# A ring of eight mask tiles, output products spread over four steps, and an image read moved to another queue

## The chip, the cores and the metric

The program runs on one core of a Trainium2 chip. The metric is the device time of one execution in microseconds (us).

## What is computed

Two layers are applied to an image batch `x` of shape [2, 512, 64, 64]; only the first is touched here.

```
h = group_norm(x)                                   # 32 groups
xproj = h @ in_w + in_b                             # 512 -> 512 per pixel
f = gelu(layernorm(depthwise3x3(h)))
offset, mask = f @ off_w + off_b, softmax9(f @ mask_w + mask_b)   # 16 groups x 9 points
s[pixel, g] = sum over 9 points of mask * bilinear(xproj padded, pixel + grid + offset)
x = x + s @ out_w + out_b                           # the residual
x = x + layer1(group_norm(x))                       # four branches of convolutions, untouched
```

## The kernel before

Everything is done for one image, then for the other. The normalised image lies in `H`, 512 channels as four tiles of 128 partitions, with a border of one pixel. Three stages of an image matter here.

**The cell loop** goes over eight chunks of eight image rows. Each chunk makes the projection (stored to `proj_d` by SP) and, from offsets and masks, the weights of a 7 x 7 window around each pixel, accumulated by DVE in `cell_acc` (lines L1606 and L1611). When DVE is done with a chunk, SP stores `cell_acc` to `cell_d` with 28 transfers (`store_cells`, L432), and POOL then clears `cell_acc` for the next chunk (L675). In between POOL raises the variances of the next chunk to the power -0.5 (`inverse_root`, L655); DVE waits for that in `centre` (L1564). POOL is in order: what stands ahead of an `inverse_root` delays it.

**The end of the loop.** POOL clears the sampling ring `w_ring` (L679), SP and ACT load the first four mask tiles, and a barrier of all engines follows. The cells of chunk 7 are not yet stored at that point.

**Sampling** goes over eight units of an image: two halves `h` of 32 rows, each with four quarters `q` of 16 columns. A unit is eight steps `k`. A step multiplies 110 source pixels (five rows of 22, from `p_ring`) with a mask tile of weights (16 groups, L1194), accumulating in four PSUM banks. A mask tile comes in two blocks: SP loads block 0, ACT block 1, with one transfer per source row (five, or three for k = 7; L400). The ring has four slots, so tile k goes where tile k - 4 was, and waits in `slot_free` for the step that reads it. The sources come in two parts of four steps (`load_sources`, SP, L409).

At the end of a unit ACT copies the four banks to `s_buf` (L906). The next unit's first step waits for these copies; it begins each bank with a product of zeros (L1191). After step k = 1 of the next unit PE does the output products of the copied unit: four `project_sampled`, 32 matrix instructions (L1165), after each of which DVE adds the residual into `H` (L1653). The order on ACT is written out by hand, and decides much:

```python
def unit(h, q, first, done):
    for k in range(first, KSTEPS):
        slot_free(act, done, k, held)
        load_weights(act, h, q, k, 1)
    held(act, o_ps, done * CT + CT)
    for ct in range(CT):
        act.wait_ge(bank_done, done * CT + (ct + 1))
        act.activation(...)        # bank to s_buf, L906
```

So ACT issues no load of a unit before it has copied the unit ahead of it. SP's `unit_loads` has no copies. It waits for four steps of the unit ahead before source part 0, and for all of it (`bank_done`) before source part 1 and tile 4.

At the start of the sampling stage SP reads the first half of the plain image into `H` for the residual (four transfers, L567), then SP and ACT store the cells of chunk 7 (14 transfers each, L432), and only then come the loads of tiles 4 to 7 of the first unit. POOL reads the second half of the image at the same time (four transfers, L682). Later POOL stores the finished first half (`store_x1`, L443), and three quarters of the second half.

Of the kernel before, what the change touches and what calls it, by code (L numbers as in the profile page):

```python
# [68 lines left out]
W_TILE = 2 * KWIN * BLOCK * GROUPS  # L69
W_SLOTS = 4  # L70
MID = C // 2
# [103 lines left out]
def conv_preact_program(nc, x, chan, in_w, in_b, wom, bom, out_w, w31, wmain_o, w33_o, w1_o, wa_o,  # L175
                        bn, fuse, score, score_col, consts, out):
    with ExitStack() as ctx:
# [3 lines left out]
        def sem(name):  # L181
            return ctx.enter_context(nc.semaphore(name))
# [46 lines left out]
        def views(*shapes):  # L229

            at, made = 0, []
            for s in shapes:
                n = 1
                for d in s:
                    n *= d
                v = R[:, at:at + n]
                if len(s) > 1:
                    names = "abcdef"[:len(s)]
                    v = v.rearrange(f"p ({' '.join(names)}) -> p {' '.join(names)}",
                                    **{names[i]: s[i] for i in range(len(s))})  # L240
                made.append(v)
                at += n
            assert at <= REGION, at
            return made
# [33 lines left out]
        om_ps, om_ready, tent_done, exp_done, cell_ready = (sem(s) for s in ("om_ps", "om_ready", "tent_done", "exp_done", "cell_ready"))  # L278
        fill_out, w_zero = sem("fill_out"), sem("w_zero")
        cell_zero, diag_ready, rstd_ps = sem("cell_zero"), sem("diag_ready"), sem("rstd_ps")  # L280
# [39 lines left out]
        def after_far(per_step, count):  # L320
# [10 lines left out]


        (w_ring, p_ring, _, out_w_sb, s_buf) = views(
            [W_SLOTS, 2, KWIN, BLOCK * GROUPS], [KSTEPS, C], [13824], [CT, C], [CT, PX])
        assert W_SLOTS * W_TILE + KSTEPS * C == 15360
        (f_om, f_tx, f_ty, f_wt, f_tmp, f_x, f_col, f_out, f_pos) = views(
# [54 lines left out]
        def load_weights(eng, h, q, k, block):  # L391

            slot = k % W_SLOTS
            for r in range(source_rows(k)):
                lo, hi = rows_of(k, r)
                src = bass.AP(tensor=cell_d.tensor,
                              offset=h * (HALF * W_R) + q * (2 * BLOCK * W_X) + ((KROWS * k + r) * W_R + block * (BLOCK * W_X) + lo * W_I + (WIN - 1) * W_J),
                              ap=[[W_X - W_J, REACHED], [W_I, hi - lo], [1, BLOCK * GROUPS]])
                at = r * KCOLS + block * BLOCK
                eng.dma_start(w_ring[at:at + REACHED, slot, block, r + lo:r + hi, :], src).then_inc(w_in[slot], 16)  # L400

# [8 lines left out]

        def w_needed(done, k):

            slot = k % W_SLOTS
            per = 16 * (W_DMAS[slot] + W_DMAS[slot + W_SLOTS])
            return done * per + 16 * (W_DMAS[slot] + (W_DMAS[k] if k >= W_SLOTS else 0))

        def slot_free(eng, done, k, wait):

            if k >= W_SLOTS:
                wait(eng, step_done, done * (KSTEPS - 1) + (k - W_SLOTS + 1))  # L420
            elif k == W_SLOTS - 1:
                wait(eng, bank_done, done * CT)
            else:
                wait(eng, step_done, done * (KSTEPS - 1) + (k + W_SLOTS + 1 - (KSTEPS - 1)))

# [31 lines left out]
        def _(sp):  # L457
# [49 lines left out]
            for n in range(IMAGES):  # L507
# [50 lines left out]
                sp.wait_ge(w_zero, n + 1)  # L558
                for k in range(W_SLOTS):
                    load_weights(sp, 0, 0, k, 0)  # L560
# [3 lines left out]


                for dst, src in zip(map_rows(0), image_rows(x[n], 0)):
                    sp.dma_start(dst, src).then_inc(res_x[0], 16)  # L567
                store_cells(sp, CHUNKS - 1, range(TILES // 2), cell_last)

                def unit_loads(h, q, first, done):  # L570
                    for k in range(first, KSTEPS):
                        if k == 0:
                            sp.wait_ge(step_done, done * (KSTEPS - 1) + (4 - (KSTEPS - 1)))
                            load_sources(sp, h, q, 0)
                        if k == 4 and first == 0:
# [5 lines left out]
                unit_loads(0, 0, W_SLOTS, n * UNITS_S)  # L581
                with sp.Fori(1, QUARTERS) as q:
# [61 lines left out]
        def _(pool):  # L644
# [16 lines left out]
            for n in range(IMAGES):  # L661
# [17 lines left out]
                pool.memset(w_ring, 0.0).then_inc(w_zero, 1)  # L679
# [81 lines left out]
        def _(act):  # L761
# [54 lines left out]
            for n in range(IMAGES):  # L816
# [74 lines left out]
                act.wait_ge(w_zero, n + 1)  # L891
                for k in range(W_SLOTS):
# [16 lines left out]
                unit(0, 0, W_SLOTS, n * UNITS_S)  # L909
                with act.Fori(1, QUARTERS) as q:  # L910
# [89 lines left out]
        def _(pe):  # L1000
# [95 lines left out]
            for n in range(IMAGES):  # L1096
# [82 lines left out]
                def sample(done, first):  # L1179

                    for k in range(KSTEPS):
                        pe.wait_ge(w_in[k % W_SLOTS], w_needed(done, k))
# [4 lines left out]
                        tile = w_ring[0:rows, k % W_SLOTS].rearrange("p b r (q g) -> p b (r q) g", g=GROUPS)  # L1187
                        for ct in range(CT):
                            if k == 0:
                                pe.wait_ge(s_ready, done * CT + (ct + 1))  # L1190
                                pe.matmul(ps[:, ct, :], zero_column, finite_row, start=True, stop=False)  # L1191
                            for j in range(4):
                                g = ct * 4 + j
                                ins = pe.matmul(ps[j * GC:(j + 1) * GC, ct, :].rearrange("p (b f) -> p b f", b=2)[:, :, lo * BLOCK:hi * BLOCK],  # L1194
                                                p_ring[0:rows, k, g * GC:(g + 1) * GC], tile[:, :, at * BLOCK:(at + hi - lo) * BLOCK, g],
                                                start=False, stop=(k == KSTEPS - 1))
                            if k == KSTEPS - 1:
                                ins.then_inc(bank_done, 1)
                        if k < KSTEPS - 1:
# [144 lines left out]
        def _(dve):  # L1344
# [183 lines left out]
            for n in range(IMAGES):  # L1528
# [482 lines left out]
```

## Time and profile before

| | us |
|---|---|
| median of three runs | 2828.34 |
| the runs | 2825.21 to 2828.7 |
| the profiled execution | 2829.22 |
| its span, first to last instruction | 2827.4 |

The page of the profile lists the busy time of each engine over the whole span. PE is the matrix engine, PEld its weight loads, SPq and ACTq the instruction queues of SP and ACT, where DMA issues are seen. The granted clock (PEclk) is a share of the full 2.4 GHz; 0.50 is 1.2 GHz. A bracket behind a row of the timeline gives the engine's idle time ahead of it, and what ended that.

### The profile page before, as it was taken

The page shows a single profiled execution, that of the slowest core. Times are in us where ns is not written, and L with a number is a line of the kernel's source. Part 1 is how long each engine was busy: PE and PEld are TensorE (multiplying, and loading weights), DVE is VectorE, ACT ScalarE, POOL GpSimd, SP SyncE. Part 2 cuts the span into 40 slices and gives each one's busy share as a digit, 9 for nine tenths or more (in the row PEclk, how much of TensorE's full clock was granted, in tenths as well). Part 3 has the DMA queues.
Part 4 walks back from the last instruction along what each step waited for, and adds up shares of the span by engine and source line. Part 5 has one row for each costly group of instructions (what it writes and reads, how often), then busy time and mean ns, then how long its engine had stood idle before and what let it go on. Part 6 is the DMA issues. An engine that isn't in the chain of part 4 may idle for free.

```text
span 2827.4 us, 31479 instructions
## 1 busy us (share of the span) xinstructions
PE 2148.5 (76%) x9514; PEld 1162.4 (41%) x9514; DVE 1620.1 (57%) x1950; ACT 569.9 (20%) x641; POOL 360.1 (13%) x311
## 2 busy tenths in 40 slices
PE   1779999994169686897975999999416868689797
PEld 1743433331024233386462343333103424338646
DVE  7537999998301012757283799999830101275725
ACT  0214334432000000200112433443200000020011
POOL 0020000012000001304013000001200000131402
PEclk9879999997578798899997999999757978899999
DMA  9241555545986866303151123333497686630301
GB/s 282 109 148 44 126 108 104 103 112 119 171 132 116 170 117 114 133 19 122 41 140 47 33 50 56 59 57 66 73 171 135 117 167 112 109 141 21 120 24 49
DMA packets 624222, 292.51 MB, mean 103 GB/s; under 512 B 466979, under 2 KB 572451, under 8 KB 620425
## 3 DMA queue, kind: packets, MB, share of 16 engines
q1 hardware_dynamic: 507065, 205.93, 33.9%
q0 software_dynamic: 16400, 57.16, 7.5%
q10 hardware_dynamic: 100672, 28.38, 6.8%
q8 instruction: 43, 0.70, 0.1%
q14 instruction: 42, 0.34, 0.0%
HBM read 190.83 MB, written 129.41 MB: 113 GB/s over the span
## 4 chain that ended last, share of the span: by engine, by line
PE 42%; DVE 21%; issue 11%; SPq 11%; DMA 8%; POOL 3%; ACTq 2%; ACT 1%; POOLq 0%; DVEq 0%
PE ps L1289 10%; SPq L432 9%; DVE R L1611 9%; PE ps L1165 8%; PE ps L1265 8%; PE ps L1194 7%; DMA R<-cell_d 4%; DVE R L1606 3%; PE ps L1110 2%; SPq L567 2%; ACTq L400 2%; DMA cell_d<-R 2%; POOL R L675 1%; DMA mid_d<-H 1%; DVE R L1565 1%
## 5 line engine op out<-in xcount | busy, mean ns | idle before, releaser
L1653 DVE SCALAR_TENSOR_TENSOR H<-ps,chan_sb,H 128x512 f32 x64 | 48.1, 752 | 674.8 <-PE ps L1165 674.8
L1289 PE MATMUL ps<-R 128*128 128x256 f32 x1728 | 380.1, 382 | 22.4 <-DVEq L1800 22.4
L1194 PE MATMUL ps<-R 110*32 110x176 f32 (+4 forms) x4096 | 276.3, 433 | 125.7 <-DMA R<-cell_d 125.7
L1289 PEld LDWEIGHTS ps<-R 128*128 128x128 f32 x1728 | 331.0, 192 | 72.6 <-DVEq L1800 23.6
L1110 PE MATMUL ps<-H,R 128*128 (+1 forms) x576 | 253.5, 599 | 33.8 <-POOL R L667 33.8
L1606 DVE TENSOR_TENSOR R<-R 128x1600 f32<-128x1600 f32 x144 | 261.1, 1822 | 27.0 <-POOL R L675 23.1
L1265 PE MATMUL ps<-H,R 128*128 x512 | 230.4, 612 | 53.7 <-issue 28.7
L1611 DVE TENSOR_TENSOR R<-R 128x1600 f32<-128x1600 f32 x144 | 261.8, 1818 | 0.5
L1149 PE MATMUL ps<-R 128*128 128x432 f32 x512 | 219.3, 593 | 55.6 <-ACT R L850 55.6
L1194 PEld LDWEIGHTS ps<-R 110*32 110x32 f32 (+1 forms) x4096 | 147.4, 135 | 267.0 <-DMA R<-cell_d 131.3
L1124 PE MATMUL ps<-R 128*128 128x512 f32 x512 | 245.9, 625 | 0.0
L1165 PE MATMUL ps<-R 128*128 128x512 f32 x512 | 231.9, 612 | 3.3 <-ACT R L906 3.3
L1191 PE MATMUL ps<-K,H 1*128 1x512 bf16 x64 | 38.5, 602 | 217.6 <-DVEq L380 110.7
L906 ACT ACTIVATE R<-ps 128x512 f32<-128x512 f32 x64 | 33.0, 603 | 790.7 <-PE ps L1194 790.7
L1110 PEld LDWEIGHTS ps<-H,R 128*128 128x128 f32 x576 | 110.3, 192 | 171.4 <-issue 171.4
L1149 PEld LDWEIGHTS ps<-R 128*128 128x128 f32 x512 | 108.7, 216 | 168.3 <-issue 99.4
L1265 PEld LDWEIGHTS ps<-H,R 128*128 128x128 f32 x512 | 99.2, 195 | 182.6 <-issue 182.6
L1548 DVE SCALAR_TENSOR_TENSOR R<-H,chan_sb,R 128x512 f32<-128x512 f32 x256 | 172.0, 747 | 0.0
L1124 PEld LDWEIGHTS ps<-R 128*128 128x128 f32 x512 | 102.6, 203 | 140.7 <-issue 140.5
L1165 PEld LDWEIGHTS ps<-R 128*128 128x128 f32 x512 | 99.7, 198 | 129.9 <-issue 126.2
L707 POOL DMA_INDIRECT out<-R,jobidx x64 | 77.6, 1213 | 439.6 <-DVEq L1868 361.9
L1789 DVE SCALAR_TENSOR_TENSOR R<-R 128x1056 f32<-128x1056 f32 (+2 forms) x96 | 71.7, 794 | 104.5 <-PE ps L1289 60.7
(192 smaller groups left out, 2140.4 us busy)
## 6 DMA issues: line engine op xcount, KB each, us to landing
cell_d<-zero_d SPq DMA_DIRECT2D x18, 1568.0 KB, 12.0
cell_d<-R SPq DMA_DIRECT2D x420, 56.0 KB, 3.1
R<-proj_d SPq DMA_DIRECT2D x128, 176.0 KB
R<-cell_d SPq DMA_DIRECT2D x416, 49.0 KB
R<-cell_d ACTq DMA_DIRECT2D x416, 49.0 KB
proj_d<-R SPq DMA_DIRECT2D x134, 128.0 KB, 2.2
H<-in_x SPq DMA_DIRECT2D x8, 2048.0 KB, 21.9
om_d<-R SPq DMA_DIRECT2D x16, 864.0 KB, 3.6
```

The lines of the kernel that those rows point to most:

```text
L432: eng.dma_start(dst, cell_acc[:, :, dy, k * GROUPS:(k + 1) * GROUPS]).then_inc(out_of, 16)
L707: pool.indirect_dma_start(out=out, out_offset=bass.IndirectOffsetOnAxis(ap=jobidx[:, slot, n:n + 1], axis=0), in_=rbuf[:, slot, :], in_off ...
L1110: ins = pe.matmul(ps[:, DW_BANKS[t], :], dwd[:, t, tap, :], H4[:, t, bass.ds(c * ROWS + tap // 3, ROWS), tap % 3:tap % 3 + SIDE], start=(t ...
L1124: pe.matmul(bank, hc[:, t, k * P:(k + 1) * P], in_w_sb[:, t, :], start=(t == 0), stop=False)
L1149: ins = pe.matmul(om_bank(k), y[:, t, k * P:(k + 1) * P], wom_sb[:, t, :], start=(t == 0), stop=(t == CT - 1))
L1165: ins = pe.matmul(ps[:, 4 + o, :], out_w_sb[:, t, o * P:(o + 1) * P], s_buf[:, t, :], start=(t == 0), stop=(t == CT - 1))
L1194: ins = pe.matmul(ps[j * GC:(j + 1) * GC, ct, :].rearrange("p (b f) -> p b f", b=2)[:, :, lo * BLOCK:hi * BLOCK], p_ring[0:rows, k, g * GC ...
L1265: ins = pe.matmul(ps[:, 2 * s + m, :], w, src[:, t, bass.ds(row + ky, ROWS), kx:kx + SIDE], start=(q == 0), stop=(q == len(ts) - 1))
L1289: ins = pe.matmul(ps[:, a % 4, half * QPX:(half + 1) * QPX], u[:, at:at + P], v[:, t, :, kx:kx + SIDE], start=(k == 0), stop=(k == 3 * til ...
L1548: ins = dve.scalar_tensor_tensor(out=dst, in0=src, scalar=w, in1=dst, op0=ALU.mult, op1=ALU.add)
L1606: chain.did(dve.tensor_tensor(prod[:, q % 2], tx, u, ALU.mult))
L1611: return dve.tensor_tensor(acc, acc, prod[:, q % 2], ALU.add)
```

## The change

- The ring has eight slots of one mask tile, each with its own semaphore. Four lie where the ring lay (`w_early`, cleared by POOL as before); four (`w_late`) lie over memory that the cell loop uses until its end, the last of them over `cell_acc`. After the barrier DVE clears slots 4 and 5, POOL slots 6 and 7; slot 7 waits until all 28 stores of chunk 7 have landed.
- A load of tile k now waits for step k of the unit ahead (tile 7: for its end).
- SP and ACT store the cells of chunk 7 after the loads of tiles 4 to 6, just ahead of tile 7.
- The output product o stands behind step 2 o (0, 2, 4, 6) in place of all four behind step 1.
- The first half of the image is read by POOL in the cell loop, after the clearing for chunk 5 and ahead of the `inverse_root` for chunk 6. The second half is still read by POOL in sampling, after slot 7 is cleared, one transfer at once and one more at the end of each of the first three units.

```diff
-W_SLOTS = 4
+W_SLOTS, EARLY = KSTEPS, 4
...
-        (w_ring, p_ring, _, out_w_sb, s_buf) = views(
-            [W_SLOTS, 2, KWIN, BLOCK * GROUPS], [KSTEPS, C], [13824], [CT, C], [CT, PX])
+        (w_early, p_ring, w_late, _, out_w_sb, s_buf) = views(
+            [EARLY, 2, KWIN, BLOCK * GROUPS], [KSTEPS, C], [W_SLOTS - EARLY, 2, KWIN, BLOCK * GROUPS], [2560], [CT, C], [CT, PX])
+        w_slot = [w_early[:, k] if k < EARLY else w_late[:, k - EARLY] for k in range(W_SLOTS)]
...
-        def slot_free(eng, done, k, wait):
-            if k >= W_SLOTS:
-                wait(eng, step_done, done * (KSTEPS - 1) + (k - W_SLOTS + 1))
-            elif k == W_SLOTS - 1:
+        def slot_free(eng, done, k, first, wait):
+            if first:
+                wait(eng, late_zero[(k - EARLY) // 2], done // UNITS_S * 2 + (k - EARLY) % 2 + 1)
+            elif k == KSTEPS - 1:
                 wait(eng, bank_done, done * CT)
             else:
-                wait(eng, step_done, done * (KSTEPS - 1) + (k + W_SLOTS + 1 - (KSTEPS - 1)))
+                wait(eng, step_done, done * (KSTEPS - 1) + (k + 1 - (KSTEPS - 1)))
...
-                for dst, src in zip(map_rows(0), image_rows(x[n], 0)):
-                    sp.dma_start(dst, src).then_inc(res_x[0], 16)
-                store_cells(sp, CHUNKS - 1, range(TILES // 2), cell_last)
...
                 def unit_loads(h, q, first, done):
...
-                        slot_free(sp, done, k, waits)
+                        if first and k == KSTEPS - 1:
+                            store_cells(sp, CHUNKS - 1, range(TILES // 2), cell_last)
+                        slot_free(sp, done, k, first, waits)
                         load_weights(sp, h, q, k, 0)
...
-                with pool.Fori(1, CHUNKS) as c:
+                LOWER = CHUNKS // 2 + 2
+                def clear(c):
                     inverse_root(var[:, :], TILES, c + (POW_IMAGE * n + 3))
                     held(pool, cell_out, c * CELLS_OUT + led(n * (CHUNKS - 1) * CELLS_OUT))
                     pool.memset(cell_acc, 0.0).then_inc(cell_zero, 1)
+                with pool.Fori(1, LOWER) as c:
+                    clear(c)
+                upper = n * CHUNKS + LOWER
+                pool.wait_ge(dw_ps, DW_PE * upper)
+                pool.wait_ge(dw_done, upper)
+                pool.wait_ge(hc_ready, upper)
+                for dst, src in zip(map_rows(0), image_rows(x[n], 0)):
+                    pool.dma_start(dst, src).then_inc(res_x[0], 16)
+                with pool.Fori(LOWER, CHUNKS) as c:
+                    clear(c)
...
-                for dst, src in zip(map_rows(1), image_rows(x[n], 1)):
+                for k in (6, 7):
+                    if k == 7:
+                        pool.wait_ge(cell_last, CELLS_OUT * (n + 1))
+                    pool.memset(w_slot[k], 0.0).then_inc(late_zero[(k - EARLY) // 2], 1)
+                for u, (dst, src) in enumerate(zip(map_rows(1), image_rows(x[n], 1))):
+                    if u:
+                        pool.wait_ge(bank_done, (n * UNITS_S + u) * CT)
                     pool.dma_start(dst, src).then_inc(res_x[1], 16)
...
-                store_cells(act, CHUNKS - 1, range(TILES // 2, TILES), cell_last)
                 def unit(h, q, first, done):
                     for k in range(first, KSTEPS):
-                        slot_free(act, done, k, held)
+                        if first and k == KSTEPS - 1:
+                            store_cells(act, CHUNKS - 1, range(TILES // 2, TILES), cell_last)
+                        slot_free(act, done, k, first, held)
                         load_weights(act, h, q, k, 1)
...
-                        if not first and k == 1:
-                            for o in range(CT):
-                                project_sampled(o, done)
+                        if not first and k % 2 == 0:
+                            project_sampled(k // 2, done)
...
+                for k in (4, 5):
+                    dve.memset(w_slot[k], 0.0).then_inc(late_zero[(k - EARLY) // 2], 1)
```

## Rows read from the trace of the kernel before

**Rows 1.** The page's head and first part: busy time, share, instructions.
```profile
PE 2148.5 (76%) x9514; PEld 1162.4 (41%) x9514; DVE 1620.1 (57%) x1950; ACT 569.9 (20%) x641; POOL 360.1 (13%) x311
```

**Rows 2.** Chain of waits, sampling, first image: start us, us, what.
```profile
788.21 7.28 PE ps L1194 x93
...
798.39 5.35 DMA R<-cell_d
...
840.97 4.02 DMA R<-cell_d
...
851.38 14.64 PE ps L1165 x32
866.02 12.79 PE ps L1194 x173
...
932.33 13.93 PE ps L1165 x32
```

**Rows 3.** Timeline, its start: start us, us, instruction, count, idle before, releaser.
```profile
728.56 28.92 SPq L567 DMA_DIRECT2D H<-in_x  x4
728.56 46.50 ACTq L432 DMA_DIRECT2D cell_d<-R  x14
...
757.52 25.86 SPq L432 DMA_DIRECT2D cell_d<-R  x14
760.41 1.70 POOL L682 DMA_DIRECT2D H<-in_x  x1 [26.40 <-issue]
...
783.42 7.93 SPq L400 DMA_DIRECT2D R<-cell_d  x18
...
803.97 0.60 PE L1191 MATMUL ps<-K,H 1*128 1x512 bf16 x1 [8.01 <-DMA R<-cell_d]
```

**Rows 4.** Waits, same stage: total us, times, longest us.
```profile
PE ps L1191 <- DMA R<-cell_d: 53.2, 7, 10.8
```

**Rows 5.** Timeline, chunk 5 of the cell loop, first image.
```profile
566.39 2.72 POOL L675 MEMSET R<- 128x3136 f32 x1 [46.98 <-DMA cell_d<-R]
...
580.43 2.51 POOL L655 TENSOR_TENSOR var<-var,K 128x4 f32<-128x4 f32 x1 [11.32 <-DVE var L1560]
...
583.73 0.68 DVE L1564 TENSOR_TENSOR R<-var,K 128x512 f32<-128x512 f32 x1
...
608.76 18.01 SPq L432 DMA_DIRECT2D cell_d<-R  x28
```

**Rows 6.** Windows: length, busy us of PE, PEld, DVE, ACT, POOL; PEclk, DMA, GB/s.
```profile
608.70:627.00 18.30, 18.30 (x44) 8.06 (x44) 17.96 (x27) 14.19 (x11) 0.00 (x0) 1.00 0.77 88
728.60:757.50 28.90, 11.25 (x132) 5.27 (x132) 0.00 (x0) 0.00 (x0) 5.19 (x3) 0.62 1.02 212
844.00:846.00 2.00, 0.79 (x9) 0.30 (x9) 0.00 (x0) 0.00 (x0) 0.00 (x0) 0.50 0.90 179
852.00:853.00 1.00, 1.00 (x3) 0.36 (x2) 0.00 (x0) 0.00 (x0) 0.00 (x0) 0.62 0.93 162
```

**Rows 7.** POOL's memset of the ring: ns min/median/max; its image reads' landing, first image.
```profile
L679 POOL MEMSET R<- x2: 9484/9484/9484, 695.7 to 2038.9; 128x11264 f32 x2
...
DMA to landing us min/median/max: 11.9/17.6/27.7
```

**Rows 8.** Timeline, PE in the fifth, sixth and last unit, first image.
```profile
964.82 2.05 PE L1194 MATMUL ps<-R 110*32 110x128 f32 x32 [8.30 <-DMA R<-cell_d]
...
979.23 0.60 PE L1191 MATMUL ps<-K,H 1*128 1x512 bf16 x1 [10.76 <-DMA R<-cell_d]
...
1095.70 2.84 PE L1194 MATMUL ps<-R 110*32 110x128 f32 x64 [4.47 <-DMA R<-cell_d]
```

**Rows 9.** Timeline, PE weight loads where products begin and end.
```profile
810.10 0.50 PEld L1165 LDWEIGHTS ps<-R 128*128 128x128 f32 x2 [0.52 <-issue]
...
823.91 0.19 PEld L1165 LDWEIGHTS ps<-R 128*128 128x128 f32 x1 [0.24 <-issue]
824.86 0.44 PEld L1194 LDWEIGHTS ps<-R 110*32 110x32 f32 x12 [0.76 <-issue]
```

More of the change, by code:

```diff
@@ L278, in conv_preact_program @@
         om_ps, om_ready, tent_done, exp_done, cell_ready = (sem(s) for s in ("om_ps", "om_ready", "tent_done", "exp_done", "cell_ready"))
-        fill_out, w_zero = sem("fill_out"), sem("w_zero")
+        fill_out, w_zero, late_zero = sem("fill_out"), sem("w_zero"), [sem("late_zero_dve"), sem("late_zero_pool")]
         cell_zero, diag_ready, rstd_ps = sem("cell_zero"), sem("diag_ready"), sem("rstd_ps")
@@ L330, in conv_preact_program @@
             [2, POINTS, NEAR, KG], [2, NEAR, NEAR, KG], [WIN, WIN, KG])
[L333 to L335 removed]
+        (w_early, p_ring, w_late, _, out_w_sb, s_buf) = views(
+            [EARLY, 2, KWIN, BLOCK * GROUPS], [KSTEPS, C], [W_SLOTS - EARLY, 2, KWIN, BLOCK * GROUPS], [2560], [CT, C], [CT, PX])
+        assert W_SLOTS * W_TILE + KSTEPS * C + 2560 == 29184
+        w_slot = [w_early[:, k] if k < EARLY else w_late[:, k - EARLY] for k in range(W_SLOTS)]
         (f_om, f_tx, f_ty, f_wt, f_tmp, f_x, f_col, f_out, f_pos) = views(
@@ L391, in load_weights @@
         def load_weights(eng, h, q, k, block):
-            slot = k % W_SLOTS
             for r in range(source_rows(k)):
@@ L399, in load_weights @@
                 at = r * KCOLS + block * BLOCK
-                eng.dma_start(w_ring[at:at + REACHED, slot, block, r + lo:r + hi, :], src).then_inc(w_in[slot], 16)
+                eng.dma_start(w_slot[k][at:at + REACHED, block, r + lo:r + hi, :], src).then_inc(w_in[k], 16)
         def load_sources(eng, h, q, part):
@@ L409, in load_sources @@
                 eng.dma_start(p_ring[r * KCOLS:(r + 1) * KCOLS, steps[0]:steps[0] + len(steps), :], src).then_inc(p_in[part], 16)
[L411 to L415, printed above, removed]
-        def slot_free(eng, done, k, wait):
-            if k >= W_SLOTS:
-                wait(eng, step_done, done * (KSTEPS - 1) + (k - W_SLOTS + 1))
-            elif k == W_SLOTS - 1:
+        def slot_free(eng, done, k, first, wait):
+            if first:
+                wait(eng, late_zero[(k - EARLY) // 2], done // UNITS_S * 2 + (k - EARLY) % 2 + 1)
+            elif k == KSTEPS - 1:
                 wait(eng, bank_done, done * CT)
             else:
-                wait(eng, step_done, done * (KSTEPS - 1) + (k + W_SLOTS + 1 - (KSTEPS - 1)))
+                wait(eng, step_done, done * (KSTEPS - 1) + (k + 1 - (KSTEPS - 1)))
         def store_cells(eng, c, tiles, out_of):
@@ L558, in _ @@
                 sp.wait_ge(w_zero, n + 1)
-                for k in range(W_SLOTS):
+                for k in range(EARLY):
                     load_weights(sp, 0, 0, k, 0)
@@ L577, in unit_loads @@
                             load_sources(sp, h, q, 1)
-                        slot_free(sp, done, k, waits)
+                        if first and k == KSTEPS - 1:
+                            store_cells(sp, CHUNKS - 1, range(TILES // 2), cell_last)
+                        slot_free(sp, done, k, first, waits)
                         load_weights(sp, h, q, k, 0)
-                unit_loads(0, 0, W_SLOTS, n * UNITS_S)
+                unit_loads(0, 0, EARLY, n * UNITS_S)
                 with sp.Fori(1, QUARTERS) as q:
@@ L675, in _ @@
                     pool.memset(cell_acc, 0.0).then_inc(cell_zero, 1)
+                with pool.Fori(1, LOWER) as c:
[8 more added lines that the diff above has]
+                    clear(c)
                 pool.wait_ge(xp_ps, led(TILES * CHUNKS * (n + 1)))
                 pool.wait_ge(om_ready, led(CHUNKS * (n + 1)))
-                pool.memset(w_ring, 0.0).then_inc(w_zero, 1)
+                pool.memset(w_early, 0.0).then_inc(w_zero, 1)
                 barrier(pool, ph(n, PH_CELLS))
-                for dst, src in zip(map_rows(1), image_rows(x[n], 1)):
+                for k in (6, 7):
[5 more added lines that the diff above has]
+                        pool.wait_ge(bank_done, (n * UNITS_S + u) * CT)
                     pool.dma_start(dst, src).then_inc(res_x[1], 16)
@@ L891, in _ @@
                 act.wait_ge(w_zero, n + 1)
-                for k in range(W_SLOTS):
+                for k in range(EARLY):
                     load_weights(act, 0, 0, k, 1)
                 barrier(act, ph(n, PH_CELLS))
-                store_cells(act, CHUNKS - 1, range(TILES // 2, TILES), cell_last)
                 def unit(h, q, first, done):
                     for k in range(first, KSTEPS):
-                        slot_free(act, done, k, held)
+                        if first and k == KSTEPS - 1:
+                            store_cells(act, CHUNKS - 1, range(TILES // 2, TILES), cell_last)
+                        slot_free(act, done, k, first, held)
                         load_weights(act, h, q, k, 1)
@@ L907, in unit @@
                                        ps[:, ct, :].rearrange("p (b r q) -> p b r q", b=2, q=BLOCK), ACT.Copy).then_inc(s_ready, 1)
-                unit(0, 0, W_SLOTS, n * UNITS_S)
+                unit(0, 0, EARLY, n * UNITS_S)
                 with act.Fori(1, QUARTERS) as q:
@@ L1181, in sample @@
                     for k in range(KSTEPS):
-                        pe.wait_ge(w_in[k % W_SLOTS], w_needed(done, k))
+                        pe.wait_ge(w_in[k], (done + 1) * (16 * W_DMAS[k]))
                         if k % 4 == 0:
@@ L1186, in sample @@
                         at, rows = lo - (KROWS * k - (WIN - 1)), KCOLS * source_rows(k)
-                        tile = w_ring[0:rows, k % W_SLOTS].rearrange("p b r (q g) -> p b (r q) g", g=GROUPS)
+                        tile = w_slot[k][0:rows].rearrange("p b r (q g) -> p b (r q) g", g=GROUPS)
                         for ct in range(CT):
```

## The prediction, made before the change was run

> **What bounds the kernel now.** I read the page's first part, then the chain of waits and the timeline of the sampling stage, then the waits and windows of its stretches. PE is busy for 76% of the span [rows 1], so the loss has to be looked for where PE stands still. In sampling it does so at three places.
>
> The first is the start. From 728.6 us SP is occupied for 28.9 us by four image reads and then for 25.9 us by 14 cell stores; ACT's 14 stores take 46.5 us [rows 3]. Tiles 4 to 7 come behind that: PE resumes only at 788.2 [rows 2], and the second unit starts at 804.0, 75.4 us after the stage [rows 3].
>
> The second is the boundary between units. PE waits for a mask tile at each of the seven, 53.2 us in all or 7.6 each [rows 4]. The chain there runs from ACT's copy to ACT's load of tile 0, whose last transfer is issued at 840.97 and takes 4.0 us [rows 2]. Inside a normal unit no tile is late: products 14.6 and six steps 12.8 follow each other without a break [rows 2].
>
> The third are the stores of finished image parts, which slow the tiles of the fifth unit (8.3 us ahead of step 6, and 10.8 at the boundary after it) and of the last (4.5 us) [rows 8].
>
> **The start, per image.** The image reads leave SP, and the cell stores go behind tiles 4 to 6. POOL clears four tiles in 9.48 us [rows 7], so one costs 2.4. A DVE memset of that size is not in the trace; anything from near 0 to POOL's 2.4 leaves the order the same, and I take 2.4. Fifteen transfers at 0.44 (7.93 us for 18 [rows 3]) put the stores 9 us into the stage. One queue issues 28 stores in 18.0 us [rows 5] at a DMA share of 0.77, and the fullest stretch here shows 1.02 [rows 6]. Two queues therefore need between 9 us (issue alone) and the full 18; by the shares it is 18.0 x 0.77 / 1.02 = 13.6, which I take. So 22.6; landing about 4.0 as the tile load in [rows 2] gives 26.6; clearing slot 7 gives 29.0; three transfers 1.3 and a landing of some 4.7 (between 4.0 and 5.4 [rows 2]) give 35.0, the short last step 36. The boundary behind it costs the 8.0 of now [rows 3] and about 1 more, since POOL's reads of the second half fall there. The second unit would start at 45 where it is 75.4: a gain of 30 (26 to 35 by the bounds of the stores, 20 if the landings double as well).
>
> **The boundary, which the ring does not remove.** With eight slots a tile may be loaded a unit ahead, and SP does that for tiles 0 to 3. ACT cannot: its loads for a unit stand in its program behind the copies of the unit ahead, which need that unit's last step. The chain copy, issue, landing stays, and so do the 7.6 us. What changes is its company. SP waits for the same last step and then issues source part 1 and tiles 4 to 7, where it now issues tiles 0 to 3. At the boundary at 796 to 804 a source part was issued just ahead, and tile 0 took 5.35 us to land where others take 4.0 [rows 2]. So I add 1.2 to six boundaries: 7 (0 to 15). At the second and third of them an image read of 1 MB is issued in the same moment. Under the store of the fifth unit the boundary is 10.8 instead of 7.6 [rows 4, 8]: 3 more, so twice 3 makes 6 (0 to 9).
>
> The Trainium skill says of this ("DMA: Bandwidth & Descriptors", section "Queues, rings and completion order") that a DMA engine takes turns between queues, a whole packet at a time. By that rule SP's source rows, 2 KB in one piece, would take four times the share of ACT's pieces of 512 B, and tile 0 would wait for nearly the whole source part. Rows 2 show a part of such a delay, 1.35 us and not the whole. What it would make of the time is the second rival below, worked out there from rows.
>
> **The spread products.** The same 32 matrix instructions are done, but PE changes between steps and products four times a unit instead of once. Weight loads wait 0.52 us at the first change and 0.76 at the second where 0.24 is normal [rows 9], together 0.80 more. Not all of that is lost to the array: 32 products take 13.93 us at full clock, 0.435 each [rows 2], which leaves some 0.2 for both changes. I take 0.3 (0.2 to 0.8). Three more pairs in seven units make 6.3 (4 to 17).
>
> After the wait PE comes back at a granted clock of 0.50, the 1.2 GHz level, and still has it in the first steps [rows 6]. In the third unit it rises only within the 853rd us, 7.4 us after the restart; products that start later than the rise take 13.93 us, those that start before it 14.64 [rows 2, 6]. Steps 0 and 1 fill the 6.2 us from the restart to 851.4 [rows 2]; step 1 is about 2.4 of them, by what a later step takes, so product 0 now starts some 3.8 us after the restart. Taking the rise at 6.5 us, some 2.7 us run at half speed, so 1.3 lost where about 0.55 was lost before and 0.2 in step 1: 0.55 more, seven times, is 4 (0 to 9).
>
> **The stores.** Products end later, so the store of the first half starts at the end of the fifth unit and not in its middle. The 8.3 us ahead of step 6 go, since its tile is there; the boundary then meets the store at its densest, and waits some 8 in place of 3 above normal [rows 8]. I take a gain of 4 (from 10 gained to 4 lost). In the last unit the 4.5 us go too; the store then runs into the final one, for which I take 3.5 back: a gain of 1 (4.5 to a loss of 4).
>
> **The moved read in the cell loop.** POOL issues four reads at 569.1, after its clearing [rows 5]. In sampling three went out at once and the fourth was held up for 26.4 us, until the third had nearly landed (27.7 us) [rows 3, 7]. SP's reads were beside them there, at 212 GB/s in all [rows 6]; without that half of the traffic I halve it to 14. The fourth then goes out at 572.5 + 14 = 586.5, is done at 588.2, and the `inverse_root` (2.5 us) at 590.7, where DVE wants it at 583.7 [rows 5]. DVE is the engine that sets the pace of the loop, and PE, ACT and SP follow it through the same value. So 7 lost an image. The lower end is 0, if a fourth read fits; the upper is with the whole 27.7 us: 572.5 + 27.7 + 1.7 + 2.5 - 583.7 = 20.7.
>
> **The sum.** Per image: - 30 + 7 + 6 + 6.3 + 4 - 4 - 1 + 7 = - 4.7, for two - 9.4. The profiled execution took 2829.2 (span 2827.4 and 1.8 around it), so 2819.8; the median of the runs is 0.9 lower, so I say 2819.
>
> **The rivals.**
> - *The new costs stay small.* If sources, reads and the fourth read hide, the 20 us an image of boundary, reads and loop go back to a few: twice 16 less, about 2787. For it: in the cell loop POOL is idle for 11.3 us ahead of the `inverse_root` [rows 5]. Against: rows 2 and 8 do show late tiles in company.
> - *The burst at the boundary.* Tile 0 waits for the whole source part: 0.8 MB (18 rows of 22 pixels, 2 KB each) at 179 GB/s [rows 6] is 4.5 us, of which ACT's copies hide some 1; so 3.5 in place of 1.2, 14 times, 32 us more, less what overlaps with the reads: some 2840. It decides if a normal boundary grows from 7.6 to about 9.5 or more.
> - *POOL stuck in the loop*, the one on the other side: the fourth read is held up as long as now, 20.7 an image in place of 7. That is 27 more, 2846. It decides from 12 us an image on. The Trainium skill names a mechanism that would do this ("SBUF — State Buffer", the box on the "DVE blocks DMA" trap): descriptors of POOL's transfers are written by POOL itself, which DVE can shut out in its two-port modes. No row here shows that.
> - *The ring removes the boundary.* 14 x 7 us less, 2720; the order on ACT speaks against it.
> - *The start does not move*, because slot 7 waits for all stores: the gain of 30 shrinks to the 20 of the worst case, 2839 at these other costs.
>
> **How the numbers follow.** Forecast 0.45 (its own range 2806 to 2832); small costs 0.20; burst 0.12; stuck POOL 0.14; boundary removed 0.04; start unmoved 0.05. A measurement here tells about 0.2% from no change, 5.7 us. Of the forecast's 0.45, 0.31 lie below 2822.6, 0.12 within and 0.02 above the bound. Faster: 0.31 + 0.20 + 0.04 = 0.55. Within: 0.12 + 0.03 of the burst and the start = 0.15 and some, 0.17. Slower: 0.28. For the range I leave out the removed boundary, the best of the small costs and the worst of the stuck POOL: 2784 to 2850.
>
> **What would show it.** In the trace after, the second unit starts some 45 us into the stage; PE still waits 7 to 10 us for ACT's tile 0 at every boundary; products stand in four groups with product 0 partly at 1.2 GHz; in chunk 5 POOL's fourth read stands between the clearing and the `inverse_root`, and DVE has a gap ahead of L1564. I am wrong if boundaries vanish, if the second unit starts later than 60 us, or if DVE's gap in the loop is above 12 us or none.

## The result, and the profile after

The changed kernel is slower: 2871.73 us (median of four runs, 2868.81 to 2874.08) against 2828.5 for the kernel before on the same chip, a ratio of 1.0145, 95% interval 1.0125 to 1.0166. The forecast was 2819 with a range up to 2850, so its sign and its range both missed.

The page's head and first part, to be read beside [rows 1]:

```profile
span 2866.7 us, 31449 instructions
...
PE 2182.6 (76%) x9514; PEld 1152.2 (40%) x9514; DVE 1630.4 (57%) x1954; ACT 570.1 (20%) x641; POOL 379.1 (13%) x323
```

The span grew by 39.3 us. PE has the same 9514 instructions and 34.1 us more to do with them: a first hint that part of the loss is not waiting at all. In the new kernel the zero products are L1201 (before L1191), the sampling steps L1204 (L1194), the output products L1175 (L1165), ACT's copies L916 (L906), POOL's `inverse_root` L647, DVE's `centre` L1573.

PE's waits for tiles in the sampling stage of the first image, from its timeline (start us, us, instruction, count, idle before and what ended it); the first is tile 7 of the first unit, the others with L1201 are the boundaries. They answer to [rows 3, 4, 8]:

```profile
773.35 0.94 PE L1204 MATMUL ps<-R 66*32 66x48 f32 x32 [21.21 <-DMA R<-cell_d]
793.54 0.60 PE L1201 MATMUL ps<-K,H 1*128 1x512 bf16 x1 [19.25 <-DMA R<-cell_d]
...
843.85 0.60 PE L1201 MATMUL ps<-K,H 1*128 1x512 bf16 x1 [13.88 <-DMA R<-cell_d]
...
893.94 0.60 PE L1201 MATMUL ps<-K,H 1*128 1x512 bf16 x1 [13.37 <-DMA R<-cell_d]
...
938.83 0.60 PE L1201 MATMUL ps<-K,H 1*128 1x512 bf16 x1 [9.26 <-DMA R<-cell_d]
...
984.00 0.60 PE L1201 MATMUL ps<-K,H 1*128 1x512 bf16 x1 [9.74 <-DMA R<-cell_d]
...
1032.64 0.60 PE L1201 MATMUL ps<-K,H 1*128 1x512 bf16 x1 [9.65 <-DMA R<-cell_d]
...
1077.79 0.60 PE L1201 MATMUL ps<-K,H 1*128 1x512 bf16 x1 [8.72 <-DMA R<-cell_d]
```

The stage began at 732.65, so the second unit starts 60.9 us into it, where it was 75.4 and 45 was forecast. Every boundary is still there; the seven cost 83.9 us where they cost 53.2 [rows 4]. The two that meet an image read are at 13 to 14.

The same stage grouped by line, each with busy time, mean ns of one, and idle before; first of the kernel before, then of the changed one:

```profile
L1194 PE MATMUL ps<-R 110*32 110x176 f32 (+4 forms) x2048 | 138.3, 433 | 62.3 <-DMA R<-cell_d 62.3
L1165 PE MATMUL ps<-R 128*128 128x512 f32 x256 | 115.8, 611 | 1.6 <-ACT R L906 1.6
```

```profile
L1204 PE MATMUL ps<-R 110*32 110x176 f32 (+4 forms) x2048 | 142.3, 433 | 25.8 <-DMA R<-cell_d 25.7
L1175 PE MATMUL ps<-R 128*128 128x512 f32 x256 | 133.1, 670 | 1.6 <-ACT R L916 1.6
```

Waits for tiles add up to 62.3 + 53.2 = 115.5 before and 25.7 + 83.9 = 109.6 after: of the 36.6 us by which the waits of the steps shrank, 30.7 came back at the boundaries. Meanwhile the same 256 product instructions take 17.3 us longer.

The start, in the timeline of the queues and POOL:

```profile
742.95 19.64 SPq L426 DMA_DIRECT2D cell_d<-R  x14
...
743.14 20.11 ACTq L426 DMA_DIRECT2D cell_d<-R  x14
...
768.14 2.44 POOL L688 MEMSET R<- 128x2816 f32 x1 [33.04 <-DMA cell_d<-R]
770.53 1.73 POOL L692 DMA_DIRECT2D H<-in_x  x1
...
774.65 1.68 POOL L692 DMA_DIRECT2D H<-in_x  x1 [2.39 <-PE ps L1204]
...
774.90 16.66 SPq L400 DMA_DIRECT2D R<-cell_d  x20
```

The 28 stores take 20 us on two queues, no less than the 18.0 on one [rows 5], and POOL begins to clear slot 7 at 35.5 us into the stage. Then, within five microseconds, two image reads go out and SP begins its loads for the next unit, around ACT's tile 0.

A later boundary without an image read, in the timeline of SP's and ACT's queues, and the chain of waits across it and the one at 832 (start us, us, what):

```profile
929.77 2.21 SPq L409 DMA_DIRECT2D R<-proj_d  x5
...
930.22 0.36 ACTq L400 DMA_DIRECT2D R<-cell_d  x1
```

```profile
832.70 10.93 DMA R<-cell_d
...
847.77 6.50 PE ps L1175 x8
...
932.22 6.40 DMA R<-cell_d
...
942.77 5.09 PE ps L1175 x8
...
952.80 3.63 PE ps L1175 x8
```

ACT's copy, issue and transfer are the chain as before, but the transfer takes 6.4 us beside a source part, and 10.9 with an image read as well, where it took 4.0 [rows 2]. The first product of a unit (eight instructions) takes 4.7 to 6.5 us, the others 3.6.

In the cell loop, chunk 5 (answers to [rows 5]):

```profile
563.50 2.72 POOL L669 MEMSET R<- 128x3136 f32 x1 [46.97 <-DMA cell_d<-R]
566.16 5.19 POOL L678 DMA_DIRECT2D H<-in_x  x3
...
584.96 1.70 POOL L678 DMA_DIRECT2D H<-in_x  x1 [13.61 <-issue]
586.67 1.05 POOL L647 TENSOR_TENSOR var<-var,K 128x4 f32<-128x4 f32 x1
587.75 0.69 DVE L1573 TENSOR_TENSOR R<-var,K 128x512 f32<-128x512 f32 x1 [6.83 <-POOL var L647]
```

The fourth read is held up for 13.6 us, and DVE waits 6.8 for the value behind it.

### The profile page after: what moved, and what is told of

Its sections match the earlier page's. It is cut to its first block, busy times and chain, and to the rows that moved or that the text cites. A ratio compares the mean times of both kernels' runs of the same rounds, so it can differ in the third digit from the quotient of the medians.

```text
span 2866.7 us, 31449 instructions
## 1 busy us (share of the span) xinstructions
PE 2182.6 (76%) x9514; PEld 1152.2 (40%) x9514; DVE 1630.4 (57%) x1954; ACT 570.1 (20%) x641; POOL 379.1 (13%) x323
## 4 chain that ended last, share of the span: by engine, by line
PE 42%; DVE 21%; issue 12%; DMA 10%; SPq 7%; ACTq 3%; POOL 3%; ACT 1%; POOLq 0%; DVEq 0%
PE ps L1298 10%; PE ps L1175 9%; DVE R L1620 8%; PE ps L1204 8%; PE ps L1274 8%; SPq L426 7%; DMA R<-cell_d 5%; DVE R L1615 3%; PE ps L1120 2%; DMA cell_d<-R 2%; ACTq L400 2%; DMA mid_d<-H 1%; ACTq L426 1%; POOL R L669 1%; DVE R L1574 1%
## 5 line engine op out<-in xcount | busy, mean ns | idle before, releaser
L1204 PE MATMUL ps<-R 110*32 110x176 f32 (+4 forms) x4096 | 284.1, 432 | 50.5 <-DMA R<-cell_d 50.5
L1175 PE MATMUL ps<-R 128*128 128x512 f32 x512 | 264.4, 666 | 3.3 <-ACT R L916 3.3
L1201 PE MATMUL ps<-K,H 1*128 1x512 bf16 x64 | 38.5, 602 | 279.8 <-DMA R<-cell_d 167.4
L1134 PE MATMUL ps<-R 128*128 128x512 f32 x512 | 248.4, 631 | 0.0
L1204 PEld LDWEIGHTS ps<-R 110*32 110x32 f32 (+1 forms) x4096 | 134.7, 129 | 222.2 <-issue 128.1
L916 ACT ACTIVATE R<-ps 128x512 f32<-128x512 f32 x64 | 33.0, 602 | 807.2 <-PE ps L1204 807.2
L1175 PEld LDWEIGHTS ps<-R 128*128 128x128 f32 x512 | 103.8, 213 | 142.6 <-issue 138.9
L1801 DVE SCALAR_TENSOR_TENSOR R<-R 128x1056 f32<-128x1056 f32 (+2 forms) x96 | 71.7, 795 | 105.4 <-PE ps L1298 60.7
```

Source lines behind the costliest of these rows:

```text
L1134: pe.matmul(bank, hc[:, t, k * P:(k + 1) * P], in_w_sb[:, t, :], start=(t == 0), stop=False)
L1175: ins = pe.matmul(ps[:, 4 + o, :], out_w_sb[:, t, o * P:(o + 1) * P], s_buf[:, t, :], start=(t == 0), stop=(t == CT - 1))
```

## The experiments

The theory: the boundary is kept by ACT's program order (loads of a unit behind the copies of the one ahead), and the change made it dearer by what it set beside ACT's tile 0, while the spread products cost PE time of their own. The rival: the DMA engines have no more to give in this stage, so the tiles are late in any order. Each median stands beside its ratio to the kernel before, which ran in the same batch (its median lay between 2828.1 and 2833.2). What an edit is worth against the changed kernel is the difference of the two ratios, at 28.3 us for 1%; by the intervals such a difference is uncertain by some 8 to 14 us.

**ACT's loads ahead of its copies.** ACT issues tiles 0 to 6 of the next unit before it copies the finished one, and tile 7 behind the copies.

```diff
-                    for k in range(first, KSTEPS):
-                        slot_free(act, done, k, first, held)
-                        load_weights(act, h, q, k, 1)
...
+                def unit(done, h, q):
+                    load(h, q, range(KSTEPS - 1), 0, done + 1)
+                    copies(done)
+                    load(h, q, [KSTEPS - 1], 0, done + 1)
```

> The changed kernel (2871.7 us), with ACT's loads of the next unit's tiles 0 to 6 put ahead of its copies of the unit at hand, and tile 7 behind them. Theory 1, the order of ACT's program: ACT's block of tile 0 is asked for only after the copies, so it meets all that SP and POOL ask for at the same moment; asked for a unit early it is there, and a boundary holds only the copies, some 2 to 3 us in place of 12.0 (167.4 us over 14). That is 14 x 9 = 126 us less, and 1 to 2 more a boundary if PE keeps its full clock: 2715 to 2750. Theory 2, the transfers as such: eight tiles in flight are more than the DMA engines carry, and the wait moves to a later tile: within 15 us of 2871.7.

Measured: 2743.27, ratio 0.9672 [0.9629, 0.9715]. That is 0.0473 below the changed kernel's 1.0145, or 134 us. A boundary in PE's timeline, and the first product behind it (here L1184):

```profile
834.70 0.39 PE L1210 MATMUL ps<-K,H 1*128 1x512 bf16 x1 [0.17 <-ACT R L918]
...
837.68 5.08 PE L1184 MATMUL ps<-R 128*128 128x512 f32 x8
```

At five of the seven boundaries the wait is the copy alone, 0.2 us; units take 33.4 to 38.2 us. The transfers are the same ones, so the rival falls. The zero product takes 0.39 in place of 0.60: PE crosses the boundary at a granted clock of 1.00. The clock still falls soon after: it is 0.50 from 838 to 840, with PE busy all along, and product 0 takes 5.08. In the first image it does so behind four of the five boundaries with a wait of 0.2, and in the fastest version below behind none of the five at 0.2 to 0.4, where product 0 takes 3.70. So the wait at the boundary is not all that sets the clock; what else does is open.

**The boundary's company, one part at a time.** SP's source part 1, with tiles 4 to 7 behind it, goes out after the first step of its own unit, instead of at the end of the unit ahead, so it comes behind the boundary. In a second kernel POOL's reads of the second half go out after the third step of a unit instead of at the boundary ahead of it.

```diff
-                            sp.wait_ge(bank_done, done * CT)
+                            sp.wait_ge(step_done, done * (KSTEPS - 1) + 1)
                             load_sources(sp, h, q, 1)
```

> The changed kernel, with SP's source part 1 and its tiles 4 to 7 asked for after step 0 of their own unit rather than at the end of the unit ahead. Theory 1, first form (SP's burst delays ACT's tile 0): landing of tile 0 falls from about 6 us to 4 where no image read runs, so the boundaries without a read fall from 9.2 to about 7.0 and those with one by as much or more: 14 x 2.2 = 30 us less, some 2840. Rival (POOL's reads and ACT's own following tiles delay it): no change within 6 us of 2871.7.

```diff
-                        pool.wait_ge(bank_done, (n * UNITS_S + u) * CT)
+                        pool.wait_ge(step_done, (n * UNITS_S + u) * (KSTEPS - 1) + 3)
```

> The changed kernel, with the last three reads of the second image half asked for after step 2 of a unit rather than at its end. If the reads delay ACT's tile 0, the second and third boundary of an image fall from 13.8 to about 9.2 and the first from 19 to about 14, six in all by 4.6: 28 us less, some 2844. If SP's burst is the whole delay: within 6 us of 2871.7. If a read delays tiles wherever it stands: the wait moves to a later step and the time stays.

Measured: 2846.86, ratio 1.0045 [1.0027, 1.0063], and 2844.37, ratio 1.0043 [1.0028, 1.0057]: each is worth 28 to 29 us. Three boundaries of the first in PE's timeline, then one of the second:

```profile
888.17 0.60 PE L1201 MATMUL ps<-K,H 1*128 1x512 bf16 x1 [10.39 <-DMA R<-cell_d]
...
929.23 0.60 PE L1201 MATMUL ps<-K,H 1*128 1x512 bf16 x1 [4.63 <-DMA R<-cell_d]
...
988.75 2.48 PE L1204 MATMUL ps<-R 110*32 110x160 f32 x32 [4.17 <-DMA R<-cell_d]
```

```profile
789.00 0.60 PE L1201 MATMUL ps<-K,H 1*128 1x512 bf16 x1 [13.93 <-DMA R<-cell_d]
...
834.64 0.60 PE L1201 MATMUL ps<-K,H 1*128 1x512 bf16 x1 [8.89 <-DMA R<-cell_d]
```

Without SP's burst a boundary costs 4.63, at 929, 1024 and 1066 alike: the bare chain of copy, issue and landing. With it, 9.26; with the read instead, 10.4 to 10.8; with both, 13 to 14. The read at the first boundary, too, is worth 5.3 us (19.25 to 13.93). Under the store of the first half there is no gain: the boundary at 975.81 costs 10.46, and the sixth unit waits 4.17 at 988.75 and 3.28 after it.

**The products behind step 1 again.** The ring and all else stay.

```diff
-                        if not first and k % 2 == 0:
-                            project_sampled(k // 2, done)
+                        if not first and k == 1:
+                            for o in range(CT):
+                                project_sampled(o, done)
```

> The changed kernel, with all four output products behind step 1 as before the change. If spreading them costs by itself (product 0 at 1.2 GHz, 5.1 to 6.5 us in place of 3.6, and more changes between steps and products): 14 x about 2 = 28 us less, some 2843. If the spread gives late tiles time: more than 2871.7, since steps 1 to 3 then wait for ACT's tiles.

Measured: 2813.82, ratio 0.9926 [0.9892, 0.996]: 62 us below the changed kernel, more than the whole of its loss against the kernel before. The products grouped by line, first image, then a boundary and the first matmul behind the last unit in the timeline:

```profile
L1175 PE MATMUL ps<-R 128*128 128x512 f32 x256 | 115.4, 610 | 1.7 <-ACT R L916 1.7
```

```profile
1003.85 10.19 SPq L400 DMA_DIRECT2D R<-cell_d  x20
...
1009.56 0.34 ACTq L400 DMA_DIRECT2D R<-cell_d  x1
...
1014.29 2.21 SPq L409 DMA_DIRECT2D R<-proj_d  x5
...
1016.04 0.60 PE L1201 MATMUL ps<-K,H 1*128 1x512 bf16 x1 [7.16 <-DMA R<-cell_d]
...
1119.08 0.57 PE L1029 MATMUL ps<-ag,K 128*128 128x8 f32 x2 [11.31 <-DVE ag L1505]
```

The products are back at 115.4 us. The boundary fell too, from 9.65 to 7.16: SP is still issuing tiles 0 to 3 when the unit ends, so its source part comes 4.7 us after ACT's first issue instead of 0.5 us ahead of it. Behind the last unit of the first image PE waits 11.31, as before the change (11.36), where it waits 17.26 in the changed kernel. In the second image that gain is lost again to a wait of 14 us for one of the final stores (`mid_d<-H`), which took 27.7 us to land; no run shows why. To part the products from SP's timing, the same with SP's source part late:

> The changed kernel with the products behind step 1 and SP's second burst behind step 0. Products behind step 1 gave 58 us. If 30 of these were PE's own (slow clock at product 0, more changes) and the rest that SP came to its burst later, taking the burst away gives little more: 2800 to 2813. If the two are independent, 25 more go: about 2789.

Its edit is that of this experiment and of SP's above. Measured: 2806.47, ratio 0.9921 [0.9893, 0.9949]. Against 1.0045 with the spread products that is 35 us, or 2.5 a unit. So of the 62, some 35 are the spread's own price where SP's burst is out of the way, and some 27 came through SP's timing.

**The moved read.** By itself, in the kernel before, with nothing else of the change (the loop of POOL as in the changed kernel, the four reads gone from SP):

```diff
-                for dst, src in zip(map_rows(0), image_rows(x[n], 0)):
-                    sp.dma_start(dst, src).then_inc(res_x[0], 16)
...
+                for dst, src in zip(map_rows(0), image_rows(x[n], 0)):
+                    pool.dma_start(dst, src).then_inc(res_x[0], 16)
```

> The kernel before, with only the first half's image read moved from SP to POOL in the cell loop; ring of four, cell stores and products as before. If the gain at the start comes from the read alone, the second unit starts some 25 to 30 us after the barrier less than the 75.4 of before, say 50, with 7 us lost in the loop an image: 2 x 19 = 38 us less, about 2791. If the ring is needed to get tiles 4 to 7 past the cell stores: the second unit at 60 or later, and 2806 to 2825.

Measured: 2807.64, ratio 0.9912 [0.9887, 0.9936]. DVE's wait in the loop and PE's first resumption in sampling, in the timeline:

```profile
587.75 0.69 DVE L1574 TENSOR_TENSOR R<-var,K 128x512 f32<-128x512 f32 x1 [6.79 <-POOL var L653]
...
773.50 5.30 PE L1204 MATMUL ps<-R 110*32 110x176 f32 x64 [29.73 <-DMA R<-cell_d]
...
789.70 0.60 PE L1201 MATMUL ps<-K,H 1*128 1x512 bf16 x1 [7.55 <-DMA R<-cell_d]
```

With the old ring and the stores still ahead of tile 4, the second unit starts 57.2 us into the stage. The changed kernel needs 60.9. So the earlier start comes from the read that left SP; the ring and the moved stores, in the company they have in the changed kernel, add nothing to it (without that company it is 55.8, below).

In the changed kernel, the four reads put behind the `inverse_root` for chunk 6 and ahead of the clearing:

```diff
+                inverse_root(var[:, :], TILES, LOWER + (POW_IMAGE * n + 3))
...
+                held(pool, cell_out, ...)
+                pool.memset(cell_acc, 0.0).then_inc(cell_zero, 1)
-                with pool.Fori(LOWER, CHUNKS) as c:
+                with pool.Fori(LOWER + 1, CHUNKS) as c:
```

> The changed kernel (2871.7 us), with the four reads of the cell loop issued behind the inverse_root of chunk 6, not ahead of it. If what DVE waits for is POOL held up by its fourth read (6.8 us ahead of L1573), the wait goes: 14 us less, 2858. If the read itself costs the loop, by the room it takes on the DMA engines: within 6 us of 2871.7, the wait then being on the cell stores.

Measured: 2862.79, ratio 1.0095 [1.0065, 1.0125]: 14 us by the ratios, 9 by the medians; the two gaps hold 14. The timeline shows them gone; DVE's step (here L1576) stands 0.8 us behind the value:

```profile
578.70 2.51 POOL L647 TENSOR_TENSOR var<-var,K 128x4 f32<-128x4 f32 x1 [11.33 <-DVE var L1572]
...
581.17 5.19 POOL L679 DMA_DIRECT2D H<-in_x  x3
...
582.00 0.68 DVE L1576 TENSOR_TENSOR R<-var,K 128x512 f32<-128x512 f32 x1
```

**The cures together.** First SP's source part late, POOL's reads late and the loop's reads behind, with ACT's order as in the changed kernel:

> The changed kernel (2871.7 us) with three of the cures, ACT's order left as it was: SP's second burst behind step 0, the three reads in mid-unit, the reads of the loop behind the inverse_root. If company at the boundary and the read in the loop are what put the change above the kernel before, boundaries come to about 4.6 us (what sp_late shows where no read ran) and the sum is 2871.7 - 25 - 27 - 9 = 2811. If the two kinds of company overlap, so that taking either away already gives most of it: 2830 to 2845.

Measured: 2806.61, ratio 0.993 [0.9911, 0.9946]. Four boundaries are at 4.6 to 4.7 (the one under the store is at 10.51), and the second unit starts at 55.8 us. The company and the loop's gap are thus enough to make the change slower: without them it gains 0.7%, spread products and all. Then ACT's order as well, and that once more with the products behind step 1:

> The changed kernel with four cures at once: ACT's loads ahead of its copies, SP's second burst behind step 0, the three reads of the second half in mid-unit, the reads of the loop behind the inverse_root. ACT's order alone gave 2743. The other cures then have little left at the boundary (2 to 3 us, the copies), so 14 for the loop and 5 to 15 for the start and the fifth unit: 2715 to 2730. If the cures were independent, 14 + 25 + 27 less: about 2680.

> The same four cures, with the output products behind step 1 in place of 0, 2, 4 and 6. If spreading costs by its changes between steps and products and by the slow clock at product 0, this is 10 to 25 us below the spread form. If the spread cost was only that SP asked for its burst earlier, nothing is left of it here: within 6 us of the spread form. If the copies and tiles need the time that spread products give: above it.

Measured: 2731.94, ratio 0.9636 [0.9603, 0.9669], and 2796.47, ratio 0.9865 [0.9836, 0.9894]. The first is the fastest version of all, but by the ratios only 10 us below ACT's order alone, which is within the uncertainty: with ACT's tile early, SP's burst and POOL's reads hardly meet anything late. The second is the surprise. The products behind step 1, which gained 62 us in the changed kernel, cost 65 here. Its timeline at the third unit:

```profile
818.59 13.41 SPq L400 DMA_DIRECT2D R<-cell_d  x20
...
834.62 0.60 PE L1213 MATMUL ps<-K,H 1*128 1x512 bf16 x1 [11.13 <-DMA R<-cell_d]
```

SP asks for tiles 0 to 3 of the next unit after the fourth step, which now lies behind all products, and the 20 transfers end only at 832.0. SP's tile 0 is the last to arrive. ACT is late as well: it issues loads until 829.8, and only then, 6.6 us after the last step, makes its copies, so that some 8.6 of the 11.13 us would stay without SP's tile. In these runs the spread products pay off only together with ACT's loads ahead of its copies.

**The start.** The fastest version, with ACT's and SP's loads for the second unit (tiles 0 to 6, and 0 to 3) moved ahead of tile 7 of the first; the lines of ACT:

```diff
+                store_cells(act, CHUNKS - 1, range(TILES // 2, TILES), cell_last)
+                load(0, 1, range(KSTEPS - 1), 0, n * UNITS_S + 1)
                 load(0, 0, [KSTEPS - 1], EARLY, n * UNITS_S)
```

> The four cures with spread products (2731.9 us), and at the start of the stage the loads of the second unit, tiles 0 to 6 on ACT and part 0 with tiles 0 to 3 on SP, put between the cell stores and tile 7 of the first unit. If the 18 to 24 us between tile 7 and the second unit are the time of those loads, the second unit starts at about 45 us in place of 61: 25 to 32 us less, 2700 to 2707. If they only delay the cell stores' landing and so tile 7: within 6 us of 2731.9.

Measured: 2735.72, ratio 0.9682 [0.9665, 0.9698], no gain. The timeline:

```profile
764.06 24.25 ACTq L400 DMA_DIRECT2D R<-cell_d  x38
766.29 14.59 SPq L400 DMA_DIRECT2D R<-cell_d  x23
...
793.52 0.93 PE L1221 MATMUL ps<-R 66*32 66x48 f32 x32 [40.73 <-DMA R<-cell_d]
```

Tile 7 now waits behind those loads, 40.7 us instead of 21.3, and the boundary behind it is gone: the second unit starts at 61.5 us, where it started at 60.7 without this edit. Moving these loads only exchanged one wait for the other. Whether fewer or larger store transfers would shorten the start was not tried.

## Why the prediction was wrong, step by step

The forecast named the right mechanism, the boundary that the ring does not remove. It failed in the sizes, above all in the step "the start, per image": a gain of 30, of which half came, less even than the 20 of the rival "the start does not move". The second unit starts past the 60 us that the prediction named as a sign of being wrong. The first image's account, by the unit starts and waits:

| step | predicted | measured | from |
|---|---|---|---|
| start to second unit | -30 | -14.5 | 75.4 to 60.9 |
| waits at boundaries 2 to 7 and inside units 5, 6 | +13 - 4 = +9 | +13.6 | 54.7 to 68.3 |
| spread products, outside waits | +10.3 | +16.3 | units 2 to 8 |
| last unit and what follows it | -1 | +1.4 | 4.5 less, 5.9 more |
| read in the cell loop | +7 | +6.8 | DVE's gap |
| sum | -4.7 | +23.6 | |

The second image gives about +19 (from its first zero product to ACT's first step of the next stage 404.4 to 416.7, DVE's gap 6.6); together 43, of which the span shows 39.3. Most of the rest is that the first image's chunk 5 is cleared 2.9 us earlier than before (563.50 above, 566.39 [rows 5]), for which no run shows a cause.

- **The start.** Two sub-steps failed. "By the shares it is 13.6, which I take": two queues took 19.6 and 20.1 us, beyond even the upper bound of 18. A share of DMA busy time is no rate: it rose from 0.77 on one queue to 1.60 on two, while the bytes moved only from 88 to 99 GB/s ([rows 6], and the first window below). Tile 7's step came 40.7 us into the stage, not 35. The larger miss is "the boundary behind it costs the 8.0 of now and about 1 more": it cost 19.25. SP, too, could load nothing of the second unit while tile 7 stood ahead of it in order, so its 20 loads, ACT's and two reads met there.
- **The boundary.** The chain from ACT's copy to tile 0 held, and moving ACT's loads ahead removed it (0.2 us left). Its company was undersized: plain boundaries 4, 6 and 7 grew by 2.6 on average, not 1.2; the two with a read by 6.4 each, not 4.2. The second rival put the price of the whole source part at 3.5 and its decision at boundaries of 9.5 or more; they lie at 8.7 to 9.7. The growth of 2.6 is nearer to the rival's price than to the forecast's 1.2; against a boundary without it, SP's burst is worth 4.6.
- **The spread products.** 16.3 instead of 10.3, or 2.3 a unit (2.5 by the pair of kernels). The windows of PE's restart at 938.83 (length, busy PE, PEld, DVE, ACT, POOL; granted clock, DMA share, GB/s), after that of the stores:

```profile
743.00:763.00 20.00, 8.26 (x108) 3.66 (x100) 0.00 (x0) 0.00 (x0) 0.00 (x0) 0.79 1.60 99
...
942.00:944.00 2.00, 2.00 (x11) 0.98 (x11) 0.00 (x0) 0.00 (x0) 0.00 (x0) 0.50 1.04 175
944.00:946.00 2.00, 2.00 (x4) 0.73 (x4) 0.00 (x0) 0.00 (x0) 0.00 (x0) 0.58 0.94 159
946.00:948.00 2.00, 2.00 (x9) 0.71 (x11) 0.00 (x0) 0.00 (x0) 0.00 (x0) 1.00 0.85 156
```

  After the wait PE is granted 0.50, the 1.2 GHz level, until 944 and most of the next two microseconds. Product 0, from 942.77, therefore lost 1.5 us (5.09 against 3.63); behind the boundary at 843.85 it lost 2.9, and over the seven units 2.0 on average, where the forecast said 1.3. Some 0.5 on average were lost before (0.7 in the third unit: 14.64 and 13.93 [rows 2]), so some 1.4 more seven times, 10 in place of 4: the clock term took the miss, and the 6 that remain for the changes are the 6.3 that was said. What it did not see at all is that the place of the products sets when SP's burst falls: that is the 27 us more of the step-1 experiment.
- **The stores and the end.** The fifth and sixth unit together took 93.8 where they took 93.6; without the spread's 2 a unit, that is the gain of 4 that was said, by another way. The boundary did not meet the store at 8 above normal (9.74, like the plain ones), and the sixth unit waited 3.7 inside instead: here the number came by luck. In the last unit the 4.5 us went as forecast, but the stretch behind it grew by 5.9, not 3.5. The final stores of SP and ACT, with POOL's late ones just ahead of them, take 12.3 us there in place of 4.8 and 6.1; with the products behind step 1 they take 4.7 and 6.1 again, so this, too, is a price of the spread.
- **The read in the loop.** The mechanism held, POOL held up by the fourth read, and the gap of 6.8 is near the 7, but by two misses that cancel: the read went out 18.7 us after the clearing in place of 17.4, and the `inverse_root` behind it took 1.05 us in place of 2.5. The third rival, POOL stuck for 20.7, did not come; 9 to 14 us were to be had by putting the reads behind the value that DVE wants.

The Trainium skill ("DMA: Bandwidth & Descriptors", section "Issuing engines are not separate DMA queues") says that transfers started from several engines end on the same DMA engines, so that a second issuer saves issuing time only. The trace agrees: 28 stores took 18.0 us on one queue and 20 on two.

## What to carry to other kernels

A deeper buffer removes a wait only if every queue that fills it can run ahead; find the queue whose loads stand behind work of the unit ahead, and move those first (here 134 us), before paying for more slots. When a change moves transfers to the moment at which another transfer is already last, price them by that one's landing in company, not alone. And a gain or a loss of one part has the sign that the rest gives it: the spread products cost 62 us with one order of loads and saved 65 with another.

## What the runs showed of the hardware

- The last of tile 0's five transfers landed 4.0 us after its issue [rows 2] beside SP's tiles, in 5.8 to 6.8 beside a source part of 2 KB rows, and in 10.5 to 10.9 with an image read of POOL as well. SP's tile 0 took 13.8 where SP and ACT both issued tile loads without a break.
- Two queues issued 28 small-piece stores no faster (20 us) than one (18.0), at twice the DMA share (1.60 and 0.77).
- Three image reads of POOL went out within 5.2 us; the fourth waited 13.6 us, in both kernels that had it ahead of the `inverse_root`.
- A wait of 9 us on PE cost more than the wait: the first sampling step and most of the product after it ran at a granted clock of 0.50. Where the wait fell to 0.2 us, the first zero product went from 0.60 to 0.39 us, but with ACT's order alone the clock still fell to 0.50 before the first step was over, while PE was busy.
